# Four graph layers on one core: transposes by DMA of float16 halves in place of TensorE transposes

## The edit

The f32 tiles are no longer transposed on TensorE. ScalarE (`x_high`, `e_high`) and GpSimd (`split_x`, `e_low`) write float16 halves in row form to `x_split` and `e_split`; a DMA transpose that SyncE issues turns each half of x (128x1024 float16) and each tile of exponentials (both halves, 128x1024 float16) into `x1T`, `x3T` and `eT`. Layers 1 and 2 share one split tile and one transposed tile, with waits between them. The factor 1024 of the exponentials moves into their bias. SyncE's program is written out for every step and has no loop. All slots of `WHEN` are new, and the side stages have 28 entries in place of 38.

```diff
-ES = 1024.0
+LOG_ES = 6.931471805599453
...
+    "sync": {"load_xt": [0], "pack": [30, 74], "load_xr": [97], "store": [255], "turn_x1": [173, 173],
+             "turn_x2": [184, 188], "turn_e": [202, 205, 207, 219], "turn_x3": [226, 237]},
...
-        h_ = {L: sb(f"x{L}_h", [P, NT, D], F16) for L in (1, 3)}
-        l_ = {L: sb(f"x{L}_l", [P, NT, D], F16) for L in (1, 3)}
-        t_ = {L: sb(f"x{L}T", [P, 2, NC, N], F16) for L in (1, 2, 3)}
+        x_split = {L: sb(f"x{L}_split", [P, 2, NT, D], F16) for L in (1, 3)}
+        x_split[2] = x_split[1]
+        t_ = {L: sb(f"x{L}T", [P, 2, NT, NC, P], F16) for L in (1, 3)}
+        t_[2] = t_[1]
...
+        e_split = sb("e_split", [P, 2, 2, N], F16)
...
+        def split_free(eng, b, L):
+
+            if L == 1:
+                eng.wait_ge(x_turned[2], count(32, b))
+            if L == 2:
+                eng.wait_ge(x_turned[1], count(32, b + 1))
+                eng.wait_ge(ax_done[1], count(NC, b + 1))
+            if L == 3:
+                eng.wait_ge(x_turned[3], count(32, b))
+                eng.wait_ge(ax_done[3], count(NC, b))
...
+            def turn_x(b, L, w):
+
+                sp.wait_ge((x_hi, x_lo)[w][L], count(1, b + 1))
+                if w == 0 and L == 1:
+                    sp.wait_ge(wh_done, count(2, b))
+                if w == 0 and L == 2:
+                    sp.wait_ge(mi_done[1], count(2, b + 1))
+                if w == 0 and L == 3:
+                    sp.wait_ge(mi_done[3], count(2, b))
+                sp.dma_start_transpose(t_[L][:, w].rearrange("p t c n -> p (t c) n"),
+                                       x_split[L][:, w].rearrange("p t d -> p (t d)")).then_inc(x_turned[L], 16)
+
+            def turn_e(b, t):
+
+                sp.wait_ge(e_hi, count(NT, b, t + 1))
+                sp.wait_ge(e_lo, count(NT, b, t + 1))
+                sp.wait_ge(yo_done, count(2, b))
+                sp.dma_start_transpose(eT[:, :, :, P * t:P * t + P].rearrange("p w k q -> p (w k) q"),
+                                       e_split[:, t % 2].rearrange("p w n -> p (w n)")).then_inc(e_turned[t % 2], 16)
...
                 pool.wait_ge(x_lo[L], count(1, b + 1))
-                pool.wait_ge(xT_done[L], count(NC, b + 1))
+                pool.wait_ge(x_hi[L], count(1, b + 1))
                 pool.wait_ge(b_ready, 2)
                 pool.tensor_tensor(res[L][:], res[L][:], deg_b[L][:], ALU.add).then_inc(bias_added[L], 1)
             def split_x(b, L):
                 pool.wait_ge(x_hi[L], count(1, b + 1))
-                pool.wait_ge(ax_done[L], count(NC, b))
-                pool.tensor_tensor(l_[L][:], res[L][:], h_[L][:], ALU.subtract).then_inc(x_lo[L], 1)
+                split_free(pool, b, L)
+                pool.tensor_tensor(x_split[L][:, 1], res[L][:], x_split[L][:, 0], ALU.subtract).then_inc(x_lo[L], 1)
+
+            def e_low(b, t):
+                pool.wait_ge(e_hi, count(NT, b, t + 1))
+                pool.wait_ge(e_turned[t % 2], count(32, b, 16 * (t // 2)))
+                pool.tensor_tensor(e_split[:, t % 2, 1, :], e[:, t % 2, :], e_split[:, t % 2, 0, :],
+                                   ALU.subtract).then_inc(e_lo, 1)
...
             def x_high(b, L):
                 act.wait_ge(ln_ready[L - 1], count(NT, b + 1))
-                act.wait_ge(ax_done[L], count(NC, b))
-                act.activation(h_[L][:], res[L][:], ACT.Copy).then_inc(x_hi[L], 1)
+                split_free(act, b, L)
+                act.activation(x_split[L][:, 0], res[L][:], ACT.Copy).then_inc(x_hi[L], 1)
...
-            def xT_high(b, L, c):
-                act.wait_ge(xT_done[L], count(NC, b, c + 1))
-                act.wait_ge(xT_used[L], count(2, b))
-                act.activation(t_[L][:, 0, c, :], side_bank(f"t{L}", c)[:], ACT.Copy).then_inc(xT_hi[L], 1)
...
-                act.wait_ge(ta_done, count(NT, b, t - 1))
+                act.wait_ge(e_lo, count(NT, b, t - 1))
...
-            def eT_high(b, t):
-                act.wait_ge(ta_done, count(NT, b, t + 1))
-                act.wait_ge(yo_done, count(2, b))
-                act.activation(eT[:, 0, :, P * t:P * t + P],
-                               side_bank("ta", t)[:].rearrange("p (k q) -> p k q", k=NT),
-                               ACT.Copy, scale=ES).then_inc(eT_hi, 1)
+            def e_high(b, t):
+                act.wait_ge(e_ready, count(NT, b, t + 1))
+                act.wait_ge(e_turned[t % 2], count(32, b, 16 * (t // 2)))
+                act.activation(e_split[:, t % 2, 0, :], e[:, t % 2, :], ACT.Copy).then_inc(e_hi, 1)
...
-            def xT_low(b, L, c):
-                dve.wait_ge(xT_hi[L], count(NC, b, c + 1))
-                dve.tensor_tensor(t_[L][:, 1, c, :], side_bank(f"t{L}", c)[:], t_[L][:, 0, c, :],
-                                  ALU.subtract).then_inc(xT_lo[L], 1)
...
-                dve.tensor_tensor(mcol[:, 0, :], dmax[:], scol[:], ALU.add).then_inc(m_step, 1)
+                dve.scalar_tensor_tensor(mcol[:, 0, :], dmax[:], -5.0e30, scol[:], ALU.max, ALU.add).then_inc(m_step, 1)
...
-                dve.tensor_scalar(nm2[:], mcol[:, 1, :], -1.0e30, -1.0, ALU.max, ALU.mult).then_inc(nm2_ready, 1)
+                dve.tensor_scalar(nm2[:], mcol[:, 1, :], -1.0, LOG_ES, ALU.mult, ALU.add).then_inc(nm2_ready, 1)
...
-            def eT_low(b, t):
-                dve.wait_ge(eT_hi, count(NT, b, t + 1))
-                dve.scalar_tensor_tensor(eT[:, 1, :, P * t:P * t + P],
-                                         side_bank("ta", t)[:].rearrange("p (k q) -> p k q", k=NT), ES,
-                                         eT[:, 0, :, P * t:P * t + P], ALU.mult, ALU.subtract).then_inc(eT_lo, 1)
...
-                dve.tensor_scalar(esum2[:], esum[:], 1.0e-30, ES, ALU.max, ALU.mult).then_inc(einv_step, 1)
+                dve.tensor_scalar(esum2[:], esum[:], 1.0e-30, None, ALU.max).then_inc(einv_step, 1)
...
+            def project_turned(dst, w, i, xT):
+
+                for t in (2 * i, 2 * i + 1):
+                    pairs = [q for k in range(NC) for q in split_pairs(xT[:, 0, t, k, :], xT[:, 1, t, k, :],
+                                                                       WH[w][:, k, :], WL[w][:, k, :])]
+                    mm = product(dst[:, D * (t % 2):D * (t % 2) + D], pairs)
+                return mm
...
-            def transpose_x(b, L, c):
-                pe.wait_ge(ln_ready[L - 1], count(NT, b + 1))
-                pe.wait_ge(*bank_free(f"t{L}", c, b))
-                bank = side_bank(f"t{L}", c)
-                for t in range(NT):
-                    mm = pe.transpose(bank[:, P * t:P * t + P], res[L][:, t, P * c:P * c + P], ident[:])
-                mm.then_inc(xT_done[L], 1)
...
-                pairs = [(s[L][:, t, P * c:P * c + P], aT[:, t, :]) for s in (h_, l_) for t in range(NT)]
+                pairs = [(x_split[L][:, w, t, P * c:P * c + P], aT[:, t, :]) for w in range(2) for t in range(NT)]
...
-                pe.wait_ge(xT_lo[L], count(NC, b + 1))
+                pe.wait_ge(x_turned[L], count(32, b + 1))
                 pe.wait_ge(*bank_free(f"mi{L}", i, b))
                 bank = side_bank(f"mi{L}", i)
-                project(bank, f"{L}i", i, t_[L][:, 0], t_[L][:, 1]).then_inc(mi_done[L], 1)
+                project_turned(bank, f"{L}i", i, t_[L]).then_inc(mi_done[L], 1)
...
-            def transpose_e(b, t):
-                pe.wait_ge(e_ready, count(NT, b, t + 1))
-                pe.wait_ge(*bank_free("ta", t, b))
-                bank = side_bank("ta", t)
-                for k in range(NT):
-                    mm = pe.transpose(bank[:, P * k:P * k + P], e[:, t % 2, P * k:P * k + P], ident[:])
-                mm.then_inc(ta_done, 1)
...
-                pe.wait_ge(eT_lo, count(NT, b, t + 1))
+                pe.wait_ge(e_turned[t % 2], count(32, b, 16 * (t // 2 + 1)))
```

More of the change, by code:

```diff
@@ L43 @@
 WHEN = {
[L44 to L52, removed]
@@ L53 @@
-    "vector": {"row_max": [64 + u for u in UNIT], "evict_qk": [24, 31, 39, 44], "sum_inverse": [99, 133],
[3 rows of a table removed]
[L57 to L60, removed]
@@ L61 @@
-    "tensor": {"scores": [64 + u for u in UNIT], "transpose_p": [72 + u for u in UNIT],
[5 rows of a table removed]
-}
-SIDE_STAGES = ["q", "k", "v", "r", "y0", "t1", "ax1", "mi1", "mj1", "t2", "db", "s", "wh", "ta", "yo", "t3", "ax3",
-               "mi3", "mj3"]
+    "sync": {"load_xt": [0], "pack": [30, 74], "load_xr": [97], "store": [255], "turn_x1": [173, 173],
+             "turn_x2": [184, 188], "turn_e": [202, 205, 207, 219], "turn_x3": [226, 237]},
+    "gpsimd": {"scale_xt": [1], "split_xt": [20], "split_qk": [26, 27, 29, 44], "shift_xr": [111], "split_x1": [167],
+               "add_bias1": [170], "split_x2": [186], "split_x3": [228], "add_bias3": [231],
+               "e_low": [190, 194, 203, 213], "rsqrt": [165, 178, 221, 233]},
@@ new lines @@
+    "scalar": {"exp_scores": [67 + u for u in UNIT], "evict_pt": [72 + u for u in UNIT], "xt_high": [21],
```

(83 more changed lines are left out.)

## What the kernel has to compute

```python
def mp(x, adj, W, b):            # layers 1 and 3
    a, Wi, Wj = adj.astype(x.dtype), W[:, :256], W[:, 256:]
    return a.sum(axis=1)[None, :, None] * (x @ Wi.T + b) + a @ (x @ Wj.T)

def gat(x, adj, W, a_src, a_dst):  # layer 2
    Wh = x @ W
    l = (Wh @ a_src)[:, :, None] + (Wh @ a_dst)[:, None, :]
    l = where(adj == 0, -inf, where(l >= 0, l, 0.2 * l))
    return nan_to_num(softmax(l)) @ Wh

# x: (16, 512, 256) f32, adj: (512, 512), one for all graphs
x = layernorm(x + attention(x, adj, Wq, bq, Wk, bk, Wv, bv, Wo, bo))  # 8 heads, masked by adj
x = layernorm(x + mp(x, adj, W1, b1))
x = layernorm(x + gat(x, adj, W2, a_src, a_dst))
x = layernorm(x + mp(x, adj, W3, b3))
```

## Where the time went without the edit

| what | us |
|---|---|
| three runs | 1318.07, 1320.20, 1320.22 |
| median | 1320.2 |
| span of the profiled execution | 1321.0 |
| PE (TensorE matmul) busy | 1213.4 (92%) |
| DVE (VectorE) busy | 1120.8 (85%) |
| ACT (ScalarE) busy | 955.2 (72%) |
| POOL (GpSimd) busy | 402.3 (30%) |

### One profiled run, no edit

How to read it: one execution, slowest core, us unless ns; L and a number is a source line. 1 busy time by engine, 2 the same in 40 slices (tenths; PEclk the granted TensorE clock), 3 DMA queues, 4 the chain that set the end, 5 groups by cost and what they waited for, 6 DMA issues and landing times. The chain is left out here.

```text
span 1321.0 us, 32358 instructions
## 1 busy us (share of the span) xinstructions
PE 1213.4 (92%) x10208; PEld 876.6 (66%) x10208; DVE 1120.8 (85%) x2914; ACT 955.2 (72%) x2132; POOL 402.3 (30%) x327
## 2 busy tenths in 40 slices
PE   3878999999999999999999999999999999999765
PEld 1555767767676777767677676767667676767543
DVE  3866989989888998988899898989889898989774
ACT  3887877868686886878688786968878696876221
POOL 2214143240514324151432415142242515122212
PEclk9888999999999999999999999999999999999877
DMA  7111111011111100111110011111101111100000
GB/s 223 45 57 57 25 42 49 20 31 56 40 56 40 54 20 22 56 40 56 40 56 24 24 48 40 56 40 56 39 25 31 40 56 40 40 18 17 1 17 16
DMA packets 56656, 56.34 MB, mean 43 GB/s; under 512 B 7328, under 2 KB 51488, under 8 KB 56608
## 3 DMA queue, kind: packets, MB, share of 16 engines
q1 hardware_dynamic: 56608, 55.74, 14.9%
HBM read 22.15 MB, written 8.39 MB: 23 GB/s over the span
## 5 line engine op out<-in xcount | busy, mean ns | idle before, releaser
L477 ACT ACTIVATE pT<-pt_ps 128x512 f32<-128x512 f32 x512 | 304.7, 595 | 117.3 <-PE pt_ps L932 113.8
L468 ACT ACTIVATE p<-z,nmax 128x512 f32<-128x512 f32 x512 | 369.2, 721 | 10.6 <-DVE nmax L671 9.0
L671 DVE CUSTOM_DVE_ANT_0 z<-s_ps,mask 128x512 f32<-128x512 f32 x512 | 342.1, 681 | 14.3 <-issue 9.2
L932 PE MATMUL pt_ps<-ident,p 128*128 128x128 f32 x2048 | 312.4, 275 | 2.2 <-ACT pT L477 2.1
L932 PEld LDWEIGHTS pt_ps<-ident,p 128*128 128x128 f32 x2048 | 257.7, 143 | 54.6 <-issue 5.6
L925 PE MATMUL s_ps<-qkp 96*128 96x512 f16 x512 | 198.1, 387 | 25.7 <-DVE nmax L671 23.8
L947 PE MATMUL o_ps<-pT,v 128*32 128x256 f32 x2048 | 134.6, 386 | 2.8 <-ACT pT L477 2.8
L426 POOL TENSOR_SCALAR ve<-mv 128x4 f32<-128x4 f32 x64 | 12.4, 193 | 339.3 <-DVE mv L721 339.2
L726 DVE TENSOR_SCALAR res<-res,mv,rstd 128x256 f32<-128x256 f32 x256 | 102.2, 461 | 13.4 <-POOL rstd L430 12.0
L387 POOL TENSOR_TENSOR xt_l<-xt,xt_h 128x1024 f16<-128x1024 f32 x16 | 34.3, 2141 | 244.2 <-ACT xt_h L483 244.2
L405 POOL TENSOR_TENSOR qk<-qk 128x512 f16<-128x512 f32 x64 | 74.9, 1171 | 109.2 <-ACT qk L490 109.2
(11 more groups left out here) (123 smaller groups left out, 2596.8 us busy)
## 6 DMA issues: line engine op xcount, KB each, us to landing
qkp<-qk SPq DMA_DIRECT2D x384, 64.0 KB, 2.0
xt<-xT SPq DMA_DIRECT2D x16, 512.0 KB, 4.2
xr<-x SPq DMA_DIRECT2D x16, 512.0 KB, 3.3
out<-res SPq DMA_DIRECT2D x16, 512.0 KB, 3.2
zm<-adj SPq DMA_DIRECT2D x1, 1024.0 KB, 8.8
eT<-adjT SPq DMA_DIRECT2D x1, 1024.0 KB, 10.9
pT<-wq SPq DMA_DIRECT2D x1, 256.0 KB, 2.8
pT<-wk SPq DMA_DIRECT2D x1, 256.0 KB, 3.0
```

The lines of the kernel that those rows point to most:

```text
L468: act.activation(p[:, u % RING, :], z[:, u % RING, :], ACT.Exp, bias=nmax[:, u:u + 1], scale=-1.0, accum_out=sum_p[:, sum_column(u):sum_co ...
L477: act.activation(pT[:, grp % 2, g, :, P * (t % 2):P * (t % 2) + P], pt_ps[u % 2][:].rearrange("p (k q) -> p k q", k=NT), ACT.Copy).then_in ...
L671: dve.tensor_tensor_reduce(z[:, u % RING, :], s_ps[u % 2][:], mask[:, t, :], -SCORE, -FAR, ALU.add, ALU.min, nmax[:, u:u + 1]).then_inc(z_ ...
L932: mm = pe.transpose(pt_ps[u % 2][:, P * k:P * k + P], p[:, u % RING, P * k:P * k + P], ident[:])
```

## Expected

The prediction took TensorE to bound the kernel where the change acts: 1320 less 94 for transposes, less about 5 of waits, plus about 10 in the drain, plus about 12 for new waits gave 1243 us, 8 times in 10 between 1212 and 1320.

## Measured

The kernel now needs 4.1% more time.

The changed kernel takes 1374.7 us (median of 4 runs, 1370.8 to 1376.4) against 1320.2 us: a ratio of 1.041, 95% interval 1.038 to 1.043. It is slower by 54.5 us.

The account below looks back on a forecast made before the run.

Parts of the forecast that it names:

- the forecast gain of 77 us: Whole kernel: the change was to bring the time from 1320 us down to 1243 us.
- TensorE bounds the kernel where the change acts: Middle of the kernel: TensorE busy for 77.5 of 80 us at full clock, against 71.4 us for VectorE, next busiest.
- 94 us count in full: Transposes of x (56.5 us) and of the exponentials (37.5 us) leave TensorE; all 94.0 us come off the time.
- GpSimd's reciprocal roots queueing behind the new splits: On GpSimd: reciprocal roots wait behind longer work, though GpSimd has room; no size of its own.
- The DMA terms: DMA transposes: about 42 MB more traffic fits inside the span; latency in the drain is part of about 10 us.
- 10 us to the drain for latency: Drain: about 10 us added, as TensorE is busy for only 67.3 of 101 us and each layer awaits a DMA.
- the traffic fits: DMA queue: 42 MB more cost 150 us at some 280 GB/s, 600 us at a quarter of it, inside the span.
- the rival, transposes at an eighth of the queue's rate: DMA transposes at that rate or less take 75 us a graph and delay packing: about 1390 us; slower had 0.15.
- GpSimd's gain: On GpSimd: 16 splits of 2.1 us and 64 of 1.2 us add about 109 us of work, for which it has room.
- The 12 us for new waits in the middle: Middle of the kernel: new waits add about 12 us to the time.
- The sign: Whole kernel: faster by over 0.2% with chance 0.82, within 0.2% with 0.03, slower with 0.15.

## Afterwards

### Why the prediction was wrong

The forecast was 1243 us, the measured time 1374.7 us against 1320.2 us before. The 54.5 us can be put together from three differences between runs: moving 94 us off TensorE and laying out the schedule anew gave 8 us (1312.0 against 1320.0 us, in a kernel with no DMA transposes and VectorE's loop moved by 16 instructions), the latency of the DMA transposes took 16 us (1327.9 against 1312.0 us), and the place of VectorE's loop took 47 us (1374.7 against 1327.9 us). The sizes depend on each other: without DMA transposes the place of the loop is worth 56 us (1368.3 against 1312.0 us), and with the loop at its bad place the DMA transposes cost 6 us (1374.7 against 1368.3 us). With the loop moved, the changed kernel still takes 1327.9 us, 7 us more than the kernel before, so the forecast gain of 77 us was not there either.

**The main cause is one that the prediction did not name: VectorE's loop runs out of instructions.** The changed kernel has 13 VectorE instructions fewer ahead of the loop. Its start thereby slipped from just behind a boundary of the 8 KB blocks in which instructions are fetched to at most 4 instructions ahead of one, and the loop touches four blocks in place of three. In each pass the blocks are fetched anew. VectorE's sequencer stands still behind the branch for 2.8 us, which the instructions that VectorE still holds hide, and then once more for the next block, which nothing hides: VectorE has no work for 3.04 us. TensorE, which waits for those row maxima, falls to half its clock behind each branch (0.57 over 6.8 us in the pass looked at). 16 one-column memsets ahead of the loop took 46.8 us off, and 4 of them 47.9 us. The gap stays (3.4 us) in a kernel without any DMA transpose, 1368.3 against 1312.0 us, and it shrinks to 1.1 us (1329.5 us in all) where 88 memsets bring the fetches back but put the boundary 40 instructions behind the loop's start. So neither DMA traffic nor the fetching alone makes it: it is the short head, the few instructions of the loop ahead of the boundary. How far from the start the boundary must lie was not measured between 4 and 36 instructions; at 36 to 39, in the kernel before with 80 memsets, the gap was 0.4 us.

The Trainium skill, page "Runtime: NRT & Kernel Launch", section "Instruction fetch mechanics", says that an engine's instruction memory is a FIFO of 32 KiB (128 KiB on TensorE) refilled in 16 KiB blocks by sequential prefetch, that crossing a block is mostly hidden, and that a taken branch to a target outside the blocks held has to fetch it before the program goes on. The traces agree on the branch (the sequencer's first instruction comes 2.8 us behind it in place of 0.3 us), and on TensorE's 16 KB packets, of which none comes in its loop. They differ on VectorE's blocks, which have 8 KB, and on the crossing, which was not hidden where it came right behind the branch: 3.04 us a pass. There the measurement decides.

**"TensorE bounds the kernel where the change acts", and so 94 us count in full: this step failed too.** It rested on 77.5 us of busy time in 80. With the transposes of the kernel before replaced by cheaper products, its busy time fell by 33.2 us and the time by 9.4 us, 28%. At least 15 us of the rest turned into waits for VectorE (8.0 us more for the row maxima, 7.4 us more for the low half of the exponentials). At that share the 94 us would be worth 27 us, an estimate. All engines pass each unit of attention to each other through two PSUM buffers and share three banks for the rest; a high busy share said that TensorE had little idle time, not that nothing else would end a pass at 76 us. In the changed kernel with the 16 memsets the largest of TensorE's waits are, one for GpSimd left out:

```profile
PE s_ps L942 <- DVE nmax L707: 41.8, 62, 5.5
PE side_ps L973 <- DVE wh L827: 24.9, 14, 1.8
...
PE side_ps L973 <- DVE ax L767: 15.1, 14, 1.7
PE side_ps L973 <- DMA x1T<-x_split: 12.2, 2, 11.2
PE side_ps L973 <- DMA eT<-e_split: 12.1, 10, 6.6
```

Three of them have VectorE as releaser and no DMA: the row maxima 41.8 us, where the kernel before has 23.8 us, the low half of Wh 24.9 us and of the aggregate 15.1 us. How much of the 8 us is the new schedule's and how much the lighter TensorE's was not separated; by the estimate of 27 us the new order costs some 19 us. The prediction named one such cost, GpSimd's reciprocal roots queueing behind the new splits, and gave it no term of its own: VectorE's wait for them went from 12.0 to 41.5 us, with the loop moved too. How much of that reached the end was not measured.

**The DMA terms came out near, as far as they were named.** The forecast gave 10 us to the drain for latency and held that the traffic fits: measured were 16 us for waiting on the transposes, 8.9 of them in the drain (with what two tiles for the exponentials in place of four cost, which was not separated), and nothing for 42 MB (1311.9 with them in flight against 1312.0 us without). A transpose of 256 KB landed in 3.1 us and held SyncE for 1.2 us; the rival, transposes at an eighth of the queue's rate, did not occur: their 42 MB took 17% of 1311 us, some 184 GB/s, an estimate, against the 280 GB/s read from the queue. GpSimd's gain was forecast at 109 us and was 112 us.

**The 12 us for new waits in the middle** stood for the step that mattered and had no row behind it. The sign was lost there: with 4.07 us in each of 11 passes, 45 us, the instruction stream alone took almost four times that term, and none of the rows read shows it.

### What to carry to other kernels

Count an engine's instructions, not only its time: where a long program has a loop, look at the queue of instructions in the page (`q14` here) before and after a change, and at idle time put down to "issue" just behind the branch; if both grew, move the loop's start by a few instructions before judging the change itself. A busy share of 97% doesn't make an engine the bound of an interleave: what removing its work is worth is measured by a run that makes that work cheap and leaves every wait in place. And traffic and latency of a DMA are told apart by one run in which it is issued and its reader doesn't wait.

### What the runs showed of the hardware

- VectorE's instructions came in packets of 8 KB, about 128 of its instructions apart (as it passed records 144 and 270, or 48 and 176). TensorE's program of 6375 records, its loop counted once, came in 24 packets of 16 KB on `q8`. VectorE's loops of 302 and 312 instructions ran without any fetch of their own when they touched three blocks, and were fetched anew in each pass when they touched four.
- In every kernel with such fetches VectorE's sequencer issued its first instruction 2.8 to 3.7 us behind the branch, in place of 0.3 us. With a long head that cost 0.5 us a pass (76.91 against 76.38 us) or 0.3 us (77.46 against 77.18 us), and with a short head 4.1 us with DMA transposes in flight and 4.9 us without (81.73 against 76.82 us).
- After 3.0 us in which TensorE was busy for 1.0 us the granted clock was 0.57 in a stretch of 6.8 us that began 0.8 us later, with TensorE busy throughout. The Trainium skill, page "TensorE: Matmul & The Clock Gate", section "What's actually happening", says that the clock is set by how busy TensorE has been recently, and that it is 1.2 or 2.4 GHz. This trace agrees: its clock records hold these two levels alone, and the lower one follows the idle stretch behind each of the 11 branches.
- A DMA transpose of 128x1024 float16 within SBUF landed 3.1 us after its issue, about 85 GB/s for one by itself (256 KB in 3.1 us, an estimate), and occupied SyncE for 1.23 us.
